# A residual addition moved from VectorE to accumulating DMAs in a sparse convolution kernel

**Profiler page.** How to read it: one execution, slowest core, us unless ns; L and a number is a source line. 1 busy time by engine, 2 the same in 40 slices (tenths; PEclk the granted TensorE clock), 3 DMA queues, 4 the chain that set the end, 5 groups by cost and what they waited for, 6 DMA issues and landing times.

```text
span 2017.2 us, 27523 instructions
## 1 busy us (share of the span) xinstructions
PE 1894.1 (94%) x9979; PEld 971.5 (48%) x9979; DVE 1833.6 (91%) x1772; ACT 1207.9 (60%) x1348; POOL 136.2 (7%) x247
## 2 busy tenths in 40 slices
PE   0599999999999999999999999999999999999998
PEld 0244544555445545444545454445544555455554
DVE  7999998999999999999999999899999999999992
ACT  4656666666666656656666665666656666664442
POOL 4000000000000000000000000000000000000000
PEclk9799999999999999999999999999999999999999
DMA  8466666666566666666665665656666566654431
GB/s 255 144 182 186 190 192 177 190 192 187 183 186 184 190 182 187 185 181 192 191 191 182 187 191 180 191 178 192 180 185 193 185 192 185 188 177 129 139 114 73
DMA packets 173030, 362.39 MB, mean 180 GB/s; under 512 B 72032, under 2 KB 144096, under 8 KB 172896
## 3 DMA queue, kind: packets, MB, share of 16 engines
q1 hardware_dynamic: 140640, 155.00, 31.8%
q0 software_dynamic: 32256, 205.54, 27.4%
HBM read 232.03 MB, written 128.45 MB: 179 GB/s over the span
## 4 chain that ended last, share of the span: by engine, by line
DVE 38%; DMA 21%; issue 17%; SPq 11%; ACT 8%; PE 4%; DVEq 0%; POOL 0%; POOLq 0%; ACTq 0%
DMA xb<-x 21%; DVE mask_b L583 11%; SPq L261 10%; ACT xb L385 8%; DVE tmp L567 6%; DVE tmp L568 5%; DVE tmp L578 3%; PE banks L744 3%; DVE tmp L572 3%; DVE x L598 2%; SPq L266 1%; DVE tmp L570 1%; DVE v L608 1%; DVE v L609 1%; DVE v L610 1%
## 5 line engine op out<-in xcount | busy, mean ns | idle before, releaser
L744 PE MATMUL banks<-x,w_hi 128*128 128x444 f16 (+3 forms) x4032 | 835.1, 352 | 0.0
L744 PE MATMUL banks<-v,w_sum 128*128 128x444 f16 (+1 forms) x2688 | 583.3, 353 | 21.7 <-DVE v L610 19.3
L744 PEld LDWEIGHTS banks<-x,w_hi 128*128 128x128 f16 x4032 | 395.7, 98 | 368.2 <-issue 3.7
L385 ACT ACTIVATE xb<-xb,params 128x1792 f32<-128x1792 f32 x110 | 196.8, 1789 | 510.7 <-DMA xb<-x 505.3
L744 PEld LDWEIGHTS banks<-v,w_sum 128*128 128x128 f16 x2688 | 263.0, 99 | 264.3 <-issue 25.4
L429 ACT ACTIVATE junk<-xs,shift 128x1792 f16<-128x1792 f32 x214 | 379.7, 1774 | 7.2 <-DMA xs<-x 6.6
L744 PE MATMUL banks<-v,w_lo 128*128 128x444 f16 (+1 forms) x1344 | 328.5, 353 | 44.5 <-ACT m L408 43.1
L393 ACT ACTIVATE x<-z,params 128x1792 f16<-128x1792 f32 x112 | 200.4, 1790 | 215.8 <-DVE z L592 215.8
L744 PE MATMUL banks<-v,w_hi 128*128 128x444 f16 (+1 forms) x1344 | 328.3, 353 | 0.0
L418 ACT ACTIVATE stage<-banks,bias_s,w_pow 128x896 f32<-128x896 f32 x224 | 241.8, 1080 | 34.6 <-PE banks L800 27.5
L615 DVE TENSOR_TENSOR xs<-xs,stage 128x1792 f32<-128x1792 f32 x112 | 226.1, 2019 | 23.4 <-ACT stage L418 23.4
(11 more groups left out here) (84 smaller groups left out, 1027.5 us busy)
## 6 DMA issues: line engine op xcount, KB each, us to landing
xs<-x POOLq DMA_DIRECT2D x112, 896.0 KB, 4.8
out<-xs POOLq DMA_DIRECT2D x112, 896.0 KB, 3.8
xb<-x SPq DMA_DIRECT2D x440, 224.0 KB, 4.0
mask_dram<-mask_b SPq DMA_DIRECT2D x112, 224.0 KB, 2.1
mask_c<-mask_dram SPq DMA_DIRECT2D x112, 224.0 KB, 4.2
stage<-x SPq DMA_DIRECT2D x4, 224.0 KB, 7.3
xs<-x SPq DMA_DIRECT2D x4, 224.0 KB, 7.8
v<-weight SPq DMA_DIRECT2D x1, 576.0 KB, 3.6
```

What stands on the lines that cost most here:

```text
L385: nc.scalar.activation(blk, blk, ACT.Abs, bias=params[:, p, 1:2], scale=1.0).then_inc(abs_done, 1)
L744: return nc.tensor.matmul(dst[:, :, u:v], w, src[:, :, u + dx:v + dx], start=start, stop=stop, skip_group_check=True)
```

**Old kernel.**

| | before |
|---|---|
| time, median of 3 runs | 2023.66 us |
| span of the profiled execution | 2017.2 us |
| TensorE busy | 1894.1 us (94%) |
| VectorE busy | 1833.6 us (91%) |
| ScalarE busy | 1207.9 us (60%) |
| GpSimd busy | 136.2 us (7%) |
| moved by DMA | 362.39 MB, mean 180 GB/s |
| VectorE's addition | 226.1 us, 112 times 2019 ns |

**Task.**

```python
def _gn(v, G=32, eps=1e-5):
    g = v.reshape(B_, G, C_ // G, H_, W_)
    m = jnp.mean(g, axis=(2, 3, 4), keepdims=True)
    s = jnp.var(g, axis=(2, 3, 4), keepdims=True)
    return ((g - m) / jnp.sqrt(s + eps)).reshape(v.shape)

def _L0_conv_ref(x, weight, bias_p):
    xs = sparsify_input(x)      # 2 of 4 channels kept, by magnitude
    ws = sparsify_weight(weight)
    out = lax.conv_general_dilated(xs, ws, (1, 1), ((1, 1), (1, 1)), ...)
    return out + bias_p[None, :, None, None]

x = x + _L0_conv_ref(_gn(x), L0_conv_weight, L0_conv_bias_p)
```

**Patch.** The addition on VectorE is taken out. GpSimd issues two accumulating DMAs for each chunk, one for each half, each as soon as ScalarE has moved that half from PSUM. They read `stage`, add it to the rows in `xs` and write them there. GpSimd waits for both before it issues the store, and ScalarE waits for the accumulation of a half before it fills that half of `stage` again. Each of the two halves has its own semaphore.

```diff
--- before.py
+++ after.py
@@ -206,7 +206,8 @@
         both_kept = sem("both_kept")
         quad_done = sem("quad_done")
         set_free = sem("set_free")
-        stage_free = sem("stage_free")
+        add_begun = sem("add_begun")
+        added = [sem("added0"), sem("added1")]
 
 
         mask_dram = nc.dram_tensor("mask_dram", (QUARTERS, P * QPIX), U8).ap()
@@ -355,9 +356,20 @@
             pool.wait_ge(mask_moved, 48)
             second_image(5, 6)
 
+            def add_quad(t, p, s, q):
+
+                pool.wait_ge(set_free, QUADS * t + q + 1 + SETS)
+                pool.sem_inc(add_begun, 1)
+                half = slice(s * CPIX + q * CPIX // QUADS, s * CPIX + (q + 1) * CPIX // QUADS)
+                pool.dma_start(xs[:, p, half], stage[:, q * QROWS:(q + 1) * QROWS, :].rearrange("p h w -> p (h w)"),
+                               accum_op=ALU.add).then_inc(added[q], 16)
+
             def slot(i, b, p, s, t):
 
-                pool.wait_ge(stage_free, t + 2)
+                for q in range(QUADS):
+                    add_quad(t, p, s, q)
+                for q in range(QUADS):
+                    pool.wait_ge(added[q], 16 * (t + 1))
                 pool.dma_start(out_chan[b, :, pix(s)], xs[:, p, pix(s)]).then_inc(stored[p][s], 16)
                 if exists(t + 2 * CHUNKS):
 
@@ -411,8 +423,8 @@
             def evacuate(t, p, s, q):
 
                 act.wait_ge(quad_done, QUADS * t + q + 1)
-                if q == 0:
-                    act.wait_ge(stage_free, t + 1)
+                if not isinstance(t, int) or t > 0:
+                    act.wait_ge(added[q], 16 * t)
                 dst = stage[:, q * QROWS:(q + 1) * QROWS, :].rearrange("p (r e) w -> p e r w", e=2)
                 src = banks[:, bank_set(p, s, q), :, 0:TPIX].rearrange("p e (r w) -> p e r w", w=W)
                 nc.scalar.activation(dst, src, ACT.Identity, bias=bias_s[:, 0:1],
@@ -609,14 +621,6 @@
                 V.tensor_tensor(v16[:, ring, 2], d2, d1, ALU.subtract)
                 V.tensor_tensor(v16[:, ring, 3], d3, d1, ALU.subtract).then_inc(v_done, 1)
 
-            def residual(t, k, p):
-
-                dve.wait_ge(set_free, QUADS * (t + 1) + SETS)
-                V.tensor_tensor(xs[:, p, pix(k)], xs[:, p, pix(k)], stage[:, :, :].rearrange("p h w -> p (h w)"),
-                                ALU.add).then_inc(stage_free, 1)
-
-            dve.sem_inc(stage_free, 1)
-
             steps = [0]
 
             def step(ins, wait=True):
@@ -718,7 +722,6 @@
                     channel_stats()
                 if s == 1 and exists(t + 2 * CHUNKS):
                     keep_shift(i + 1, p)
-                residual(t, s, p)
 
             slots(dve, slot)
```

**After the run.** New time over old: 1.134, so slower.

The changed kernel takes 2295.58 us (median of 4 runs, 2295.01 to 2297.25) against 2025.48 us before, measured beside it: a ratio of 1.134 (95% interval 1.132 to 1.136). That is 270 us more, or 2.41 us for each of the 112 chunks.

What follows compares the result with a forecast made beforehand. The prediction took the loop through one block buffer, 17.1 us per chunk, as the bound. Delays from both halves summed to 1.2 to 4.4 us per chunk, likeliest 2.4, about 270 us over 112 chunks: 2290 us, range 2110 to 2560.

Steps and rivals of the forecast that it cites:

- the loop through the block buffer: Mask write to mask write, 17.1 us per chunk: mask comparison, four block loads, ScalarE's absolute value, VectorE's minima, maxima, z.
- The relief: On VectorE: taking away the addition, 2.02 us per chunk, buys only 0 to 0.2 us per chunk.
- the second half, issued among the loads: Ready just as the block loads are issued; its added traffic delays them by 1.2 to 2.4 us per chunk.
- the first by 0 to 2: First half queues behind the x load and reaches into the next mask and block transfers: 0 to 2 us.
- the added traffic: On the DMA engines: an accumulating transfer must read two operands, estimated at 2.3 to 4.7 us per chunk.
- the 2.3 us that store and load suggested: DMA engine time for 0.92 MB moved once, from store and load of x rows: 1.83 MB in 4.7 us per chunk.
- the second half's traffic delays the loads nearly in full: At the block loads: half the added traffic delays them nearly in full, 1.2 to 2.4 us.
- the time would be 2290 us: Whole kernel: 2290 us forecast, range 2110 to 2560, with chance 0.86 of being slower.
- The term of 2.4 us per chunk: Likeliest value of the summed delay per chunk, within 1.2 to 4.4 us; about 270 us over 112 chunks.
- the later store and reload cost little: Store and reload of the x rows come a few us later, but the row is needed two chunks on: little cost.

Runs made afterwards that it cites:

- second half alone by DMA: Against the kernel before, only each chunk's second half is added by an accumulating DMA, VectorE adds the first: 2188.99 us against 2019.27, ratio 1.084.
- first half alone: Against the kernel before, only each chunk's first half is added by an accumulating DMA, VectorE adds the second: 2090.12 us against 2025.86, ratio 1.031.

**Why the prediction was right, and where it was thin.**

The main cause of the 270 us is the place of the new transfers: they run beside the four block loads of the one-buffer mask loop, and the loop waits for those loads. In the mean over the middle of the run, the stretch from the first block load's issue to the absolute value that waits for the last took 9.64 us after and 6.95 before, and everything else in the loop 10.31 and 10.37. That the place counts was shown from three sides. The same half-chunk accumulation cost 1.52 us per chunk where it was issued among the loads (second half alone by DMA, 2188.99 us) and 0.57 where it was issued ahead of them (first half alone, 2090.12 us). Leaving the addition out, with no new transfer, still cost 8.6% (2200.53 us), because the store of the x rows moved in among the loads; holding that store until the loads had landed gave all of it back (2000.84 us against 2019.63 before). And delaying the change's second half until the loads had landed pushed the reload and the first half in among the next ones, and made the time 2545.20 us with the same bytes. At the same place the engine time of a transfer counts as well: plain copies in place of the accumulations took 2207.20 us, 1.62 us per chunk in place of 2.41.

On the single steps:

- That the loop through the block buffer bounds the kernel and VectorE's addition lies outside it: right. The relief was put at 0 to 0.2 us per chunk; without the addition and with the store kept out of the loads it measured 0.17 us per chunk (18.8 us / 112).
- That the second half, issued among the loads, delays them by 1.2 to 2.4 us and the first by 0 to 2: right, with 1.52 and 0.57 us per chunk when each was done alone (VectorE's half of the relief is in these numbers). Together they cost 2.41, 0.32 more than the sum of the two; the prediction had no term for this, and what makes the difference was not tried.
- That the added traffic takes 2.3 to 4.7 us of engine time per chunk: too low. GpSimd's queue grew by 5.3 us per chunk, both queues together by 4.8. With plain copies of the same bytes it was 3.2 us, so a copy within on-chip memory was already dearer than the 2.3 us that store and load suggested, and the accumulation came on top at 1.6 times. The Trainium skill, "Collectives: The Full Stack", section "The bandwidth ceiling: the fold count and why AG ≠ RS ≠ AR", says of the reduce step of collectives that it emits two read descriptors for each chunk where a copy emits one, and runs at about half the rate. That is another use of an adding transfer; the trace here agrees in direction, with 1.6 times rather than 2.
- That the second half's traffic delays the loads nearly in full: somewhat too high. Done alone it delayed them by 1.52 us per chunk, for 2.5 us of engine time more in GpSimd's queue (37.9% of 2184.0 us against 553 us) or 1.9 in both queues together. The first half did so by 0.57 us for 2.7 us.
- That the time would be 2290 us, and it was 2295.58: in part luck. The term of 2.4 us per chunk was a choice within 1.2 to 4.4 and met 2.41, but the engine time behind it was set too low, the share of it that delays the loads too high, and the 0.32 us of the two halves together was missing. The sum was closer than its terms.
- That the later store and reload cost little: right for the change, where ScalarE waited 6.9 us in all for the x rows, against 6.6 before. It is no rule: in the kernel whose second half was held until the loads had landed, the later reload lay among the loads.
- That VectorE's addition also ordered the transfers was missed altogether. It wasn't a term of this change's result, since there the store waits for the accumulations and goes out, in the period shown, at 1026.75 us, after the loads have landed at about 1026.1. But whoever had read the diff as "less on VectorE, and the rest is extra" would have expected the kernel with no addition to be as fast as before, as the author did, and it took 2200.53 us.

On how transfers beside each other share the engines, the Trainium skill, "DMA: Bandwidth & Descriptors", section "Queues, rings and completion order", says that each engine goes round the queues that have work, one packet at a time. No run here shows the turns. What the traces show is that a block load took 5.3 us to land in the median after and 4.0 before, and that the DMA engines were 98% and 87% busy beside the loads in one period of each. The median alone is a poor sign: with the second half alone by DMA it stayed at 4.0 us while the stretch of the loads grew from 6.95 to 8.49 us.

**What to carry to other kernels.**

Price a transfer that is moved or added by what it stands beside: look in the timeline for the transfers that the loop waits for, and ask what will be issued in those microseconds. An operation off the critical path can still be the timer that keeps a large transfer away from a critical one; before it is taken away, look at what it releases, and if that must stay late, say so with a wait. Ask also what the wait itself pushes later: held until the loads had landed, the store alone gave 200 us back, and the second half cost 250 us more. A busy engine (VectorE, 91%) whose work fits beside a wait of the loop is no reason to move that work to the resource that the loop waits for. A second buffer for the block loads, which would let them be issued earlier, was not tried.

**What the runs showed of the hardware beyond that.**

An accumulating transfer from and to on-chip memory took 590 us of 16-engine time for 102.8 MB (5.7 us per MB), a plain copy of the same bytes 359 us (3.5 us per MB), and store and load of x 553 us for 205.5 MB (2.7 us per MB). The first two are what GpSimd's queue grew by, so they hold what all of its transfers lose to others beside them.

In the kernel with the second half held, the longest stretch of the loads took 14.51 us with the DMA engines only 75% busy. They were not evenly so: 44% in the first 1.6 us, before the x load was issued, 100% from 1028 to 1034 us, and 35% in the last 2.9 us, while ScalarE still waited for the last load. So full engines explain the middle of the stretch and not its end; what limited the loads there was not tried.

TensorE's granted clock was 1.00 in the middle stretch before and 0.95 between 1000 and 1500 us after; with the second half held it was 0.66, a mean of the levels 2.4 and 1.2 GHz, in a stretch of 10.13 us in which TensorE was busy for 5.75 us. TensorE waited there for 4.38 us, until 1017.28 us, for a tile from ScalarE. The clock was at 1.00 until 1014 us, had fallen to 0.50 by 1016 us, while TensorE waited, and was back at 1.00 by 1022.4 us. It did not lengthen the loop: the same part took 10.11 us at 1.00.
